# The first batch of a fused attention and ternary-FFN kernel, reordered on all engines, with nine constant matmuls ahead and a sixth opening bank

## Chip, cores and metric

The kernel runs on one core of one Trainium2 chip. The metric is device microseconds of one execution, the median over runs. In what follows PE is TensorE, DVE VectorE, ACT ScalarE, POOL GpSimd, and SP the queue of SyncE, which issues nearly all DMAs.

## The reference, cut to what matters

```python
# x, ctx_1024: (4, 1024, 512) f32;  L0_ffn_weight: (512, 512)
def xattn(Q, K):                       # Q = layernorm(x), K = ctx_1024
    scores = einsum('btd,bsd->bts', K, K) * tril(ones)
    return Q + einsum('bts,bsd->btd', scores, Q)

def ffn(x, weight):                    # x = layernorm(x)
    xq = quantize_activations(x @ H)   # 4 bits per row; H is the 512 Hadamard matrix / sqrt(512)
    wq = ternary_quantize(weight)      # per output row: scale * {-1, 0, 1}
    return einsum('bsi,oi->bso', xq, wq)

x = x + xattn(layernorm(x), ctx_1024)
x = x + ffn(layernorm(x), L0_ffn_weight)
```

## The kernel before

Each of the four batches has 8 tiles of 128 rows. K arrives transposed in 8 units of 128 x 512 (4 chunks of the 512 features, times 2 halves of the rows). Each unit is split into a rounded part and a rest (`kt_hi` by ACT, `kt_lo` by DVE or POOL); the same is done with the score blocks (`a_hi` by ACT, `a_lo` by DVE, from PSUM, scaled by the row's `rstd`) and with the centred rows of x (`x_hi` by ACT, `x_lo` by DVE), so that three f32r products (hi hi, hi lo, lo hi) stand for one exact one.

**Score blocks** (`ITEMS`, lines 34 and 35) are the pieces of K K^T on and above the diagonal, transposed: 12 per batch, each of up to 512 columns and 12 matmuls (`item`, L384), one PSUM bank each, three banks in turn. A block on the diagonal gets the layer norm's residual gain added to its diagonal (`add_diagonal`, DVE) and is masked after the split (`mask_item`, POOL). In the first batch the first EARLY = 5 blocks have banks of their own (`first_banks`, line 238: three item banks and the two Hadamard banks), and blocks 0 to 2 are computed chunk by chunk as K arrives (`first_items`, L394 to L401: nine matmuls per chunk).

**Attention** of tile i (`attention`, L418) takes 3(i+1) matmuls of 512 columns. It waits for the blocks' low parts, the masks, x_lo of tile i and the low part of uh of tile i-2, whose bank it writes. Then, for each tile: ACT copies the sum to z (`keep_z`) and sums squares (`square`); DVE makes sums and differences in place (`butterfly`); POOL makes z_rstd (`z_scale`); ACT and DVE write the f16 pair uh (`split_u`, L598 and L820); SP transposes it to ut by DMA; PE multiplies by the Hadamard signs (`hadamard`, 8 short matmuls, L442); DVE finds the row's maximum (`row_scale`); ACT rounds (`quantise`, `round_q`); SP transposes q to qt; PE does the FFN (`ffn`, 4 matmuls of 512 columns, L464, bank ps_ffn); DVE scales it to y (`scale_ffn`); POOL adds z (`add_z`, L1058); SP stores y.

**Weights** are prepared in the first batch only: ACT sums absolute values (`weight_sum`, L625), POOL makes scale and thresholds and compares (`below(k)`, L1060 to L1068, one row block each), DVE completes the ternary values (`ternary`, L850), SP transposes w_tern to w_t in two DMAs, ACT makes diagonals of the scales, PE spreads them to a row (`weight_row`, L472), and ACT copies that row.

**Order.** Every engine runs a list written out by hand in its `batch`; semaphores join the engines. An instruction that waits holds up everything behind it on its engine, and the same goes for the DMA issues on SP. On PE the first batch runs attention 0, block 5, block 6, block 7, attention 1, blocks 8 and 9, attention 2, Hadamard 0, block 10, attention 3, the weight row, Hadamard 1, block 11, attention 4, attention 5 with Hadamard 2 in it, then

```python
                    attention(b, 5, 6, 12)
                    pe.wait_ge(w_row_done, 1)
                    for k in range(2):
                        pe.wait_ge(wt_in[k], 16)
                    ffn(b, 0)
                    attention(b, 5, 12, 18)
                    ffn(b, 1)
                    hadamard(b, 3)
```

and from tile 6 on one FFN in each attention. Behind tile 7 come the first five blocks of the next batch, with FFNs and Hadamards between them. The other batches have an order of their own.

## Time and profile before

| | us |
|---|---|
| three runs | 280.29, 283.11, 283.14 (median 283.11) |
| profiled execution | 282.29 |
| its span, first to last instruction | 279.7 |
| PE busy | 265.0 (95%) |
| DVE busy | 204.3 (73%) |
| ACT busy | 182.6 (65%) |
| POOL busy | 165.5 (59%) |
| DMA moved | 39.30 MB, 56.2% of 16 engines |

Times within the profile are counted from the first instruction of the span. An interval in square brackets behind a row is the time for which the engine stood idle before it, and what ended that. The durations of matmuls overlap: the distance from one start to the next is what one costs. A number such as x4 means that many instructions in a row.

### The profile page before, as it was taken

How to read it: one execution, taken by the hardware profiler on the slowest of the kernel's cores; microseconds unless marked ns; L12 is line 12 of the kernel's file. 1: busy time of each engine (PE TensorE's matmuls, PEld its weight loads, DVE VectorE, ACT ScalarE, POOL GpSimd, SP SyncE). 2: the span in 40 equal slices, each digit the busy share in tenths (PEclk: the TensorE clock that was granted, in tenths of full speed). 3: DMA queues.
4: the chain of work that ended last, by engine and by line, in shares of the span. 5: the costliest groups of instructions: out<-in, count | busy, mean ns of one | idle time of the engine just before them, and what ended most of it. 6: DMA issues, size and time to landing. Idle time of an engine off the chain costs nothing.

```text
span 279.7 us, 4603 instructions
## 1 busy us (share of the span) xinstructions
PE 265.0 (95%) x1416; PEld 209.7 (75%) x1416; DVE 204.3 (73%) x426; ACT 182.6 (65%) x324; POOL 165.5 (59%) x359
## 2 busy tenths in 40 slices
PE   3999997899999999999999999999999999999983
PEld 2988886577778888667787888767777788778741
DVE  1777679786878767787786867879687776774484
ACT  3568579957646457868745556896645854976560
POOL 0589894496683464297685645277688526441165
PEclk9999999999999999999999999999999999999998
DMA  6990565655763981565751892655757226235434
GB/s 219 365 376 9 157 145 116 111 131 138 140 141 93 254 271 23 132 142 133 159 131 56 261 262 61 103 108 131 170 149 116 67 65 77 56 60 116 93 99 183
DMA packets 66024, 39.30 MB, mean 140 GB/s; under 512 B 52816, under 2 KB 53200, under 8 KB 66000
## 3 DMA queue, kind: packets, MB, share of 16 engines
q1 hardware_dynamic: 65424, 38.35, 56.2%
q10 hardware_dynamic: 576, 0.66, 0.7%
q8 instruction: 11, 0.18, 0.3%
q14 instruction: 13, 0.11, 0.1%
HBM read 18.02 MB, written 8.39 MB: 94 GB/s over the span
## 4 chain that ended last, share of the span: by engine, by line
PE 63%; POOL 10%; DMA 7%; ACT 6%; DVE 6%; issue 5%; SPq 1%; POOLq 0%; ACTq 0%; DVEq 0%
PE ps_att L418 26%; PE ps_item L384 23%; PE ps_had L442 7%; PE ps_ffn L464 7%; DMA qt<-q 3%; POOL w_below L1068 2%; DMA kt_raw<-ctx_dram 2%; DMA ut<-uh 2%; POOL y L1058 2%; ACT v L611 2%; DVE x_lo L804 1%; ACT uh L598 1%; POOL z_rstd L1053 1%; ACT x_hi L578 1%; ACT q L621 1%
## 5 line engine op out<-in xcount | busy, mean ns | idle before, releaser
L418 PE MATMUL ps_att<-x_hi,a_hi 128*128 128x512 f32 x144 | 58.5, 406 | 1.6 <-DVE x_lo L804 1.4
L1050 POOL TENSOR_SCALAR z_var<-z_sq 128x1 f32<-128x1 f32 x32 | 7.3, 228 | 85.9 <-ACT junk L590 85.3
L418 PE MATMUL ps_att<-x_hi,a_lo 128*128 128x512 f32 x144 | 57.7, 401 | 0.0
L418 PE MATMUL ps_att<-x_lo,a_hi 128*128 128x512 f32 x144 | 56.9, 395 | 0.0
L574 ACT ACTIVATE a_hi<-ps_item,rstd 128x512 fp32r<-128x512 f32 (+3 forms) x46 | 26.3, 577 | 39.8 <-DVE ps_item L782 31.3
L1058 POOL TENSOR_TENSOR y<-y,z 128x512 f32<-128x512 f32 x31 | 41.1, 1331 | 2.6 <-DVE y L845 2.6
L384 PE MATMUL ps_item<-kt_hi 128*128 128x512 f32 (+3 forms) x172 | 40.8, 359 | 0.0
L384 PE MATMUL ps_item<-kt_lo,kt_hi 128*128 128x512 f32 (+3 forms) x172 | 37.6, 340 | 0.0
L384 PE MATMUL ps_item<-kt_hi,kt_lo 128*128 128x512 f32 (+3 forms) x172 | 37.5, 340 | 0.0
L598 ACT ACTIVATE uh<-ps_att,z_rstd 128x512 f16<-128x512 f32 x32 | 22.0, 686 | 21.7 <-POOL z_rstd L1053 18.5
L789 DVE SCALAR_TENSOR_TENSOR a_lo<-ps_item,rstd,a_hi 128x512 fp32r<-128x512 f32 (+3 forms) x46 | 27.8, 609 | 9.5 <-ACT a_hi L574 9.1
L442 PE MATMUL ps_had<-had_h,ut 128*128 128x256 f16 x256 | 33.5, 274 | 0.9 <-ACT ut L603 0.7
L820 DVE SCALAR_TENSOR_TENSOR uh<-ps_att,z_rstd,uh 128x512 f16<-128x512 f32 x32 | 23.9, 748 | 12.5 <-ACT uh L598 12.0
L384 PEld LDWEIGHTS ps_item<-kt_hi 128*128 128x128 f32 x172 | 29.1, 189 | 4.8
L804 DVE SCALAR_TENSOR_TENSOR x_lo<-x_raw,mv,x_hi 128x512 fp32r<-128x512 f32 x32 | 26.5, 829 | 8.3 <-ACT x_hi L578 8.3
L418 PEld LDWEIGHTS ps_att<-x_hi,a_hi 128*128 128x128 f32 x144 | 27.1, 188 | 7.2 <-DVE a_lo L789 1.8
L845 DVE SCALAR_TENSOR_TENSOR y<-ps_ffn,h_top,w_row 128x512 f32<-128x512 f32 x28 | 21.0, 748 | 15.7 <-PE ps_ffn L464 15.6
L418 PEld LDWEIGHTS ps_att<-x_hi,a_lo 128*128 128x128 f32 x144 | 27.0, 188 | 6.5
L611 ACT ACTIVATE v<-ps_had,round_up,h_inv 128x512 f32<-128x512 f32 x32 | 24.8, 776 | 10.6 <-DVE h_inv L833 10.5
L384 PEld LDWEIGHTS ps_item<-kt_lo,kt_hi 128*128 128x128 f32 x172 | 29.0, 188 | 2.9
L442 PEld LDWEIGHTS ps_had<-had_h,ut 128*128 128x128 f16 x256 | 22.7, 98 | 11.2 <-issue 6.4
L384 PEld LDWEIGHTS ps_item<-kt_hi,kt_lo 128*128 128x128 f32 x172 | 28.9, 189 | 2.9
(81 smaller groups left out, 482.2 us busy)
## 6 DMA issues: line engine op xcount, KB each, us to landing
kt_raw<-ctx_dram SPq DMA_DIRECT2D x32, 256.0 KB, 5.3
x_raw<-x_dram SPq DMA_DIRECT2D x31, 256.0 KB, 3.2
out_dram<-y SPq DMA_DIRECT2D x31, 256.0 KB, 3.0
w_raw<-weight_dram SPq DMA_DIRECT2D x4, 256.0 KB, 7.5
ut<-uh SPq DMA_TRANSPOSE x31, 4.1
qt<-q SPq DMA_TRANSPOSE x30, 2.5
x_raw<-x_dram ACTq DMA_DIRECT2D x1, 256.0 KB, 3.6
out_dram<-y ACTq DMA_DIRECT2D x1, 256.0 KB, 2.1
```

Source lines behind the costliest of these rows:

```text
L384: last = nc.tensor.matmul(ps, l[:, c, P * j:P * j + P], r[:, c, first:end], start=(n_step == 0), stop=(n_step == len(steps) - 1))
L418: last = nc.tensor.matmul(ps_att[i % 2][:], l[:, at:at + P], r[:, j, :], start=(n == 0), stop=(n == 3 * i + 2))
L442: last = nc.tensor.matmul(had_bank(b, i)[:, out_cols], ut[:, i % 2, NC * part + 2 * half + c, :], had_h[:, c, :], start=(c == 0 and part = ...
L464: last = nc.tensor.matmul(ffn_bank(b, i)[:], qt[:, i % QT_RING, c, :], w_t[:, c::NC, :], start=(c == 0), stop=(c == NC - 1))
L574: nc.scalar.activation(hi, ps, ACT.Copy, scale=rstd[:, j:j + 1]).then_inc(item_hi, 1)
L598: nc.scalar.activation(uh[:, i % 2, 0, :], ps_att[i % 2][:], ACT.Copy, scale=z_rstd[:, i:i + 1]).then_inc(uh_hi_done, 1)
L611: nc.scalar.activation(v[:], had_bank(b, i)[:], ACT.Identity, bias=round_up[:], scale=h_inv[:, i:i + 1]).then_inc(v_done, 1)
L789: nc.vector.scalar_tensor_tensor(out=lo, in0=ps, scalar=rstd[:, j:j + 1], in1=f32(hi), op0=ALU.mult, op1=ALU.subtract).then_inc(item_lo, 1)
L804: nc.vector.scalar_tensor_tensor(out=x_lo[:, i, :], in0=x_raw[:, i, :], scalar=mv[:, i, 0:1], in1=f32(x_hi[:, i, :]), op0=ALU.subtract, op ...
L820: nc.vector.scalar_tensor_tensor(out=uh[:, i % 2, 1, :], in0=ps_att[i % 2][:], scalar=z_rstd[:, i:i + 1], in1=uh[:, i % 2, 0, :], op0=ALU. ...
L845: nc.vector.scalar_tensor_tensor(out=to, in0=ffn_bank(b, i)[:], scalar=h_top[:, i:i + 1], in1=w_row[:], op0=ALU.mult, op1=ALU.mult).then_i ...
L1058: nc.gpsimd.tensor_tensor(y[:, i % 4, :], y[:, i % 4, :], z[:, (NT * b + i) % RING, :], ALU.add).then_inc(y_done, 1)
```

## The change

On PE, nine matmuls of a constant tile come first (`wake`), whose result nobody reads, the first batch has six opening banks, block 5 moves ahead of attention 0, block 3 starts by chunk, blocks 10 and 11 move behind attentions 3 and 4, and the FFNs start in tile 6, two per tile. The other engines' lists for the first batch follow that order. POOL makes all scales and thresholds of the weights in three instructions instead of twelve, one compare in each of its first four steps, and one instruction less per `norm` (in every batch). In every batch the third and second group of a block's matmuls change places. The other batches' lists stay.

```diff
-EARLY = 5
+EARLY = 6
+WAKE = 9
-FIRST_FREE = {5: 1, 6: 2, 7: 3}
+FIRST_FREE = {6: 2, 7: 3, 8: 1}
...
-        first_banks = [*ps_item, *ps_had]
+        first_banks = [*ps_item, *ps_had, ps_ffn]
```

SP, `batch`:

```diff
-                        transpose_q(b, 2)
-                    if s >= (5 if b == 0 else 2) and not (last and s == NT - 2):
+                    if b == 0 and 5 <= s <= 6:
+                        transpose_q(b, s - 3)
+                    if s >= (6 if b == 0 else 2) and not (last and s == NT - 2):
                         transpose_q(b, s - 2)
...
-                    if s >= 4 and not held(b, s - 4):
+                    if b == 0 and s >= 6:
+                        store(b, 2 * s - 12)
+                        store(b, 2 * s - 11)
+                    elif b and s >= 4 and not held(b, s - 4):
                         store(b, s - 4)
```

PE, `item` and the new `wake`:

```diff
+                by_chunk = at_start and k == 3
-                if end > HALF:
+                if end > HALF and not by_chunk:
                     pe.wait_ge(kt_lo_done[1], NC * b + NC)
-                steps = [... for l, r in ((kt_hi, kt_hi), (kt_hi, kt_lo), (kt_lo, kt_hi)) ...]
+                steps = [... for l, r in ((kt_hi, kt_hi), (kt_lo, kt_hi), (kt_hi, kt_lo)) ...]
                 for n_step, (c, l, r) in enumerate(steps):
+                    if by_chunk and n_step < NC:
+                        pe.wait_ge(kt_hi_done, NC + c + 1)
+                    if by_chunk and n_step == 2 * NC:
+                        pe.wait_ge(kt_lo_done[1], NC)
...
+            def wake():
+                pe.wait_ge(wake_set, 1)
+                for _ in range(WAKE):
+                    nc.tensor.matmul(ps_ffn[:], w_tern[:, 0, 0:P], w_tern[:, 0, :], start=True, stop=True)
```

PE, `weight_row`:

```diff
                 pe.wait_ge(w_diag_done, NC)
+                pe.wait_ge(item_lo, EARLY)
```

PE, `batch`, what the first batch now runs:

```diff
                 if first:
+                    attention(b, 3, 0, 12)
+                    item(b, 10)
                     weight_row()
+                    hadamard(b, 1)
+                    attention(b, 4, 0, 15)
+                    item(b, 11)
...
                     attention(b, 5, 0, 6)
                     hadamard(b, 2)
-                    attention(b, 5, 6, 12)
+                    attention(b, 5, 6, 18)
+                    hadamard(b, 3)
                     pe.wait_ge(w_row_done, 1)
...
+                    if first:
+                        attention(b, i, 0, 2 * i - 8)
+                        if i == 6:
+                            for k in range(2):
+                                pe.wait_ge(wt_in[k], 16)
+                        ffn(b, 2 * i - 12)
+                        attention(b, i, 2 * i - 8, 2 * i + 3)
+                        ffn(b, 2 * i - 11)
+                        attention(b, i, 2 * i + 3, 3 * i + 3)
```

PE, at the start:

```diff
+            wake()
             first_items()
             item(0, 3)
             item(0, 4)
+            item(0, 5)
```

ACT, first batch, behind the weight diagonals, the order is now: split_u 2, keep_z 3, square 3, centre_hi 5, quantise and round 0, item 10, split_u 3, the copy of the weight row, quantise and round 1, keep_z 4, square 4, item 11, centre_hi 6, split_u 4, the narrow identities.

DVE, first batch, behind centre_lo 4, the order is now: split_u 2, row_scale 0, butterfly 3, add_diagonal 10, centre_lo 5, ternary 1, split_item 10, split_u 3, row_scale 1, ternary 2, butterfly 4, add_diagonal 11, split_item 11, ternary 3, centre_lo 6, split_u 4, the statistics of the next batch's tile 0.

DVE, from tile 4 on, around butterfly, row scale and the low part of uh (for tile 4 butterfly and uh have moved ahead):

```diff
+                    if first and i == 5:
+                        scale_ffn(b, 0)
...
+                    if first and i == 6:
+                        scale_ffn(b, 2 * i - 10)
...
+                    if first and 5 <= i <= 6:
+                        scale_ffn(b, 2 * i - 9)
```

DVE, its first instruction:

```diff
+            nc.vector.memset(w_tern[:, 0, :], 1.0).then_inc(wake_set, 1)
```

POOL, `norm`, `thresholds` and `below`:

```diff
-                nc.gpsimd.tensor_tensor(std[:, at], var_eps[:, at], rstd[:, at], ALU.mult).then_inc(std_done, 1)
-                pool.wait_ge(std_done, NT * b + i + 1)
-                nc.gpsimd.tensor_tensor(gain[:, at], std[:, at], one[:], ALU.add).then_inc(gain_done, 1)
+                nc.gpsimd.tensor_scalar(gain[:, at], var_eps[:, at], rstd[:, at], 1.0, ALU.mult, ALU.add).then_inc(gain_done, 1)
...
+            def thresholds():
+                pool.wait_ge(w_abs_done, NC)
+                nc.gpsimd.tensor_scalar(w_scale[:], w_abs[:], 1.0 / D, QMIN, ALU.mult, ALU.max).then_inc(w_scale_done, 1)
...
             def below(k):
-                pool.wait_ge(w_abs_done, k + 1)
...
+                pool.wait_ge(w_thr_done, 2)
                 nc.gpsimd.tensor_scalar(w_below[:, k, :], w_raw[:, k, :], w_nthr[:, at], None, ALU.is_lt).then_inc(w_below_done, 1)
```

POOL, `batch` (and `below(0)` no longer stands ahead of `norm(0, 4)`):

```diff
                     if first and s == 0:
-                        below(1)
-                        below(2)
+                        thresholds()
                     if 1 <= s < 5:
                         mask_item(b, s + 7)
-                    if first and s == 1:
-                        below(3)
-                    if s >= 4 and not held(b, s - 4):
+                    if first and s < NC:
+                        below(s)
+                    if first and 5 <= s <= 6:
+                        add_z(b, 2 * s - 10)
+                        add_z(b, 2 * s - 9)
+                    elif not first and s >= 4 and not held(b, s - 4):
                         add_z(b, s - 4)
```

## Rows read from the trace of the kernel before

**Rows 1.** Busy time by stage: stretch, its length, PE, PEld, DVE, ACT, POOL, clock, DMA.

```profile
14.00:80.00 66.00, 63.31 (x341) 50.85 (x339) 52.21 (x113) 46.99 (x94) 49.50 (x115) 1.00 0.61 149
80.00:150.00 70.00, 69.44 (x376) 54.57 (x374) 52.56 (x110) 47.06 (x81) 44.62 (x91) 1.00 0.59 145
```

**Rows 2.** Timeline of the opening: start us, us, engine line op, tiles, count.

```profile
4.88 1.33 PE L394 MATMUL ps_item<-kt_hi 128*128 128x512 f32 x3 [4.88 <-ACT kt_hi L565]
...
7.93 1.16 PE L394 MATMUL ps_item<-kt_hi 128*128 128x512 f32 x3
...
8.31 0.69 DVE L773 TENSOR_TENSOR kt_lo<-kt_raw,kt_hi 128x512 fp32r<-128x512 f32 x1 [0.24 <-ACT kt_hi L565]
...
10.81 0.76 PE L394 MATMUL ps_item<-kt_hi 128*128 128x512 f32 x3
...
12.45 0.69 PE L394 MATMUL ps_item<-kt_hi 128*128 128x512 f32 x3
...
14.03 1.09 PE L384 MATMUL ps_had<-kt_hi 128*128 128x512 f32 x4
```

**Rows 3.** Timeline of PE around the three holes of the first batch.

```profile
35.60 0.73 PE L384 MATMUL ps_item<-kt_hi 128*128 128x256 f32 x4
...
37.42 0.47 PE L418 MATMUL ps_att<-x_hi,a_hi 128*128 128x512 f32 x1
...
46.60 0.39 PE L418 MATMUL ps_att<-x_hi,a_lo 128*128 128x512 f32 x1
...
48.41 0.47 PE L418 MATMUL ps_att<-x_hi,a_hi 128*128 128x512 f32 x1 [1.42 <-DVE x_lo L804]
...
51.91 0.40 PE L418 MATMUL ps_att<-x_hi,a_lo 128*128 128x512 f32 x1
...
53.44 1.02 PE L464 MATMUL ps_ffn<-w_t,qt 128*128 128x512 bf16 x4 [1.12 <-issue]
...
54.11 0.59 PE L418 MATMUL ps_att<-x_hi,a_hi 128*128 128x512 f32 x1
...
54.53 0.40 PE L418 MATMUL ps_att<-x_lo,a_hi 128*128 128x512 f32 x1
...
71.24 0.94 PE L384 MATMUL ps_item<-kt_hi 128*128 128x512 f32 x3
```

**Rows 4.** Timeline of ACT, DVE and POOL ahead of tile 3's x_lo.

```profile
23.21 0.19 ACT L625 ACTIVATION_READ_ACCUMULATOR w_below<-w_raw 128x1 f32 x1
...
29.90 1.59 POOL L1068 TENSOR_SCALAR w_below<-w_raw,w_nthr 128x512 bf16<-128x512 f32 x1
...
32.35 1.58 POOL L1068 TENSOR_SCALAR w_below<-w_raw,w_nthr 128x512 bf16<-128x512 f32 x1
...
34.29 0.57 POOL L1053 TENSOR_TENSOR z_rstd<-z_var,minus_half 128x1 f32<-128x1 f32 x1
...
34.89 0.69 ACT L598 ACTIVATE uh<-ps_att,z_rstd 128x512 f16<-128x512 f32 x1 [2.64 <-POOL z_rstd L1053]
...
36.28 0.89 DVE L804 SCALAR_TENSOR_TENSOR x_lo<-x_raw,mv,x_hi 128x512 fp32r<-128x512 f32 x1
...
38.38 2.13 POOL L1068 TENSOR_SCALAR w_below<-w_raw,w_nthr 128x512 bf16<-128x512 f32 x1
```

**Rows 5.** Timeline of SP's queue at the second transpose of w_tern.

```profile
49.51 1.23 SPq L308 DMA_TRANSPOSE w_t<-w_tern  x1
```

**Rows 6.** The tile w_t: its transposes from issue to landing.

```profile
DMA to landing us min/median/max: 3.4/3.5/3.7
```

**Rows 7.** The tile ut: its transposes from issue to landing.

```profile
DMA to landing us min/median/max: 3.1/4.1/7.4
```

**Rows 8.** Groups of the page: line, tiles, shapes, count, busy us, mean ns, idle before.

```profile
L598 ACT ACTIVATE uh<-ps_att,z_rstd 128x512 f16<-128x512 f32 x32 | 22.0, 686 | 21.7 <-POOL z_rstd L1053 18.5
...
L820 DVE SCALAR_TENSOR_TENSOR uh<-ps_att,z_rstd,uh 128x512 f16<-128x512 f32 x32 | 23.9, 748 | 12.5 <-ACT uh L598 12.0
...
L804 DVE SCALAR_TENSOR_TENSOR x_lo<-x_raw,mv,x_hi 128x512 fp32r<-128x512 f32 x32 | 26.5, 829 | 8.3 <-ACT x_hi L578 8.3
```

More of the change, by code:

```diff
@@ L108, in build @@
         minus_half = sb("minus_half", [P, 1])
-        one = sb("one", [P, 1])
         round_up = sb("round_up", [P, 1])
@@ L381, in item @@
                     pe.wait_ge(item_lo, FIRST_FREE.get(k, k - IB + 1) if at_start else NI * b + k - IB + 1)
[L382 removed]
+                steps = [(c, l, r) for l, r in ((kt_hi, kt_hi), (kt_lo, kt_hi), (kt_hi, kt_lo)) for c in range(NC)]
                 for n_step, (c, l, r) in enumerate(steps):
+                    if by_chunk and n_step < NC:
+                        pe.wait_ge(kt_hi_done, NC + c + 1)
+                    if by_chunk and n_step == 2 * NC:
+                        pe.wait_ge(kt_lo_done[1], NC)
                     last = nc.tensor.matmul(ps, l[:, c, P * j:P * j + P], r[:, c, first:end],
@@ L476, in batch @@
                 first = b == 0
-                attention(b, 0, 0, 3)
-                item(b, 5)
+                if not first:
+                    attention(b, 0, 0, 3)
+                    item(b, 5)
+                else:
+                    attention(b, 0, 0, 3)
                 item(b, 6)
@@ L697, in batch @@
                     square(b, 3)
-                item(b, 11)
-                split_u(b, 3)
-                quantise(b, 1)
-                round_q(b, 1)
-                centre_hi(b, 6)
                 if first:
+                    split_u(b, 3)
                     copy_w_row()
-                if first:
-                    narrow_identities()
+                    quantise(b, 1)
+                    round_q(b, 1)
+                    keep_z(b, 4)
+                    square(b, 4)
+                    item(b, 11)
+                    centre_hi(b, 6)
+                    split_u(b, 4)
+                    narrow_identities()
+                else:
+                    item(b, 11)
+                    split_u(b, 3)
+                    quantise(b, 1)
+                    round_q(b, 1)
+                    centre_hi(b, 6)
                 for i in range(4, NT):
@@ L713, in batch @@
                         quantise(b, i - 2)
-                    keep_z(b, i)
-                    square(b, i)
+                    if not (first and i == 4):
+                        keep_z(b, i)
+                        square(b, i)
                     if last and i == NT - 1:
@@ L721, in batch @@
                         centre_hi(b + 1, 0)
-                    split_u(b, i)
+                    if not (first and i == 4):
+                        split_u(b, i)
                     if not (last and i == NT - 1):
@@ L857, in ahead @@
                     mean_variance(b, i)
-                elif i < NT + EARLY and not last:
+                elif i < NT + STATS_AHEAD and not last:
                     statistics(b + 1, i - NT)
@@ L925, in batch @@
                 else:
-                    centre_lo(b, 5)
                     ternary(2)
+                    butterfly(b, 4)
+                    add_diagonal(b, 11)
+                    split_item(b, 11)
                     ternary(3)
+                    centre_lo(b, 6)
+                    split_u(b, 4)
                     ahead(b, STATS_AHEAD + 3, last)
-                centre_lo(b, 6)
+                if not first:
+                    centre_lo(b, 6)
                 for i in range(4, NT - 1 if last else NT):
-                    butterfly(b, i)
+                    if first and i == 5:
+                        scale_ffn(b, 0)
+                    if not (first and i == 4):
+                        butterfly(b, i)
                     row_scale(b, i - 2)
-                    if first and i == 4:
-                        scale_ffn(b, 0)
-                    elif i < NT - 1 and not held(b, i - 3):
+                    if first and i == 6:
+                        scale_ffn(b, 2 * i - 10)
+                    elif not first and i < NT - 1 and not held(b, i - 3):
                         scale_ffn(b, i - 3)
-                    split_u(b, i)
+                    if not (first and i == 4):
+                        split_u(b, i)
+                    if first and 5 <= i <= 6:
+                        scale_ffn(b, 2 * i - 9)
                     if i == NT - 1 and not last:
                         add_diagonal(b + 1, 0)
-                    if i == NT - 1 or first and i == 4:
+                    if i == NT - 1:
                         scale_ffn(b, i - 3)
@@ L1128, in _ @@
             mask_item(0, 2)
-            below(0)
             norm(0, 4)
```

73 lines of the change are left out of this document (36 added, 37 removed).

## The prediction

> **What bounds the kernel now.** I read the busy time by stage first. From 80 us on, TensorE is busy 69.44 of 70 us [rows 1]: the later batches can't absorb anything, and whatever the first batch gains or loses reaches the end one to one. The last 10 us are a tail that the diff doesn't touch. Between 14 and 80 us TensorE is busy 63.31 of 66 us [rows 1]. So the timeline of the first batch decides, and I read there the start of each matmul against the one before it; a busy time overlaps its successor, the distance of two starts doesn't.
>
> Two things are lost there. First, the clock. TensorE begins at 4.88 us, when the first converted chunk of K is there. One chunk of the opening (nine matmuls, 3 x (512+384+256) columns) takes 10.81 - 7.93 = 2.88 us before 10.81 and 14.03 - 12.45 = 1.58 us after 12.45 [rows 2]. That is the 1.2 and the 2.4 GHz level (the view's clock column says 1.00 for both stretches, so I go by the pitch); the engine had worked 10.81 - 4.88 = 5.93 us without a gap when its clock rose. Second, three holes: the attention of tile 3 starts 0.3 us late behind block 10, that of tile 5 starts at 48.41 after a matmul begun at 46.60 (pitch 0.23, so a hole of 1.58 us, released by x_lo), and FFN 0 starts at 53.44 after one begun at 51.91 (hole 1.30 us) [rows 3].
>
> **The change part by part.** Sum against the profiled execution: span 279.7 us, time 282.29 us, 2.6 us around it. The three timed runs have a median of 283.11, so the profiled one is 0.8 under it. A difference of 1%, 2.8 us, is about what a measurement of this kernel tells from none.
>
> *Wake-up matmuls.* VectorE's first instruction is now a fill of 512 columns. The engines issue from 0.7 us on; with 0.2 to 0.4 us for the fill, TensorE starts at about 1.1. Nine matmuls of 512 columns at the low level, at (2.88/3456) x 512 = 0.43 us each [rows 2], end at 5.0: 0.1 us behind the 4.88 at which the first real one could start. The time is otherwise empty, the bank (ps_ffn) and w_tern are used later, and VectorE waits until 4.87 anyway. The price is 0.1 us. The trace doesn't show when the clock rises after such work. Bounds: at once by 5.0 us, or not before 10.9 as now. I take the nearest row: 5.9 us after the start of gapless work, so 7.0. Then 2.0 us of the opening run at half speed where 5.93 did: 1.0 us lost instead of 2.95, a gain of 1.95 - 0.1 = 1.85 us. With the rise at 5.0 it is 2.6 (the first chunk then waits a little for K's low part), with none it is -0.1. K's low part of the fourth chunk is ready at 8.31 + 0.69 = 9.0 [rows 2], before the fourth chunk begins (10.6) in every case.
>
> The Trainium skill (TensorE: Matmul & The Clock Gate, section "Part 1: The HAM clock gate") says that the low clock is the default and activity releases it, and also that the same kernel shows different numbers of cold matmuls from run to run. The first half agrees with the two pitches above; the second speaks against a sharp number and no single profile can show it.
>
> *Block 5 in a sixth bank, block 3 chunk by chunk.* Block 5 now runs ahead of attention 0. It costs the same 12 matmuls; attention 0 and block 6 need only the low parts of items 0 and 1 (done at 15.6 and 18.0 now) and come at about 18.9. ps_ffn is next needed by the row sum, which has a wait for it that is met 10 us earlier. Block 3's new waits are met: K's second half is complete at 12.7, its use comes at about 14. The other order of a block's steps and the 12 matmuls are the same work. Zero.
>
> *Attention 3 ahead of block 10.* This takes away the cover of attention 3, so its inputs count. Now x_lo of tile 3 is written at 36.28 to 37.17, because VectorE waited for ScalarE's uh (34.89), that for GpSimd's z_rstd (34.29), and GpSimd was in two weight compares (29.90 and 32.35, 1.59 us each) [rows 4]. In the new order one compare stands there. Z_rstd of tile 1 begins at 34.29 less 32.35 - 29.90 = 2.45 for the second compare with its scalings, less 0.7 for compare 0, which no longer stands ahead of the statistics of tile 4, less 2 x 0.27 for two shortened gains: 30.6 (adding up GpSimd's instructions from the mask of block 4 on, I get 30.2). It ends 0.5 later, at 30.9. ScalarE has block 8's high part behind it by 31.0, then uh 31.0 to 31.7; VectorE, behind diagonal 9 until 32.0, does uh to 32.7 and x_lo 3 to 33.5 (0.69, 0.75 and 0.83 us) [rows 8]. TensorE ends Hadamard 0 at 35.60 [rows 3] less 1.85 = 33.75: no wait, 0.25 us of slack. With the clock up at 5.0 it would be there at 33.0 and wait 0.5, so the clock's extra gain is half lost here. The 0.3 us hole at 37.42 is gone: total up to the end of block 10, 2.15 us (bounds 0.2 and 2.4).
>
> *Block 11 behind attention 4, x_lo 5 earlier on VectorE.* x_lo of tile 5 was written at 47.41 behind block 11's low part. It now stands behind butterfly 3, at about 40.2; attention 5 wants it at 44.5. I checked the other inputs in the same way: uh of tile 3 at 42.2, mask of block 9 at 37.4. The hole of 1.58 us goes and nothing is late in its place for 2 us.
>
> *FFN 0 and 1 moved into tile 6.* FFN 0 waited for the second transpose of the ternary weights: issued at 49.51, when VectorE had just ended ternary 3, landed 3.5 us later at 53.0 [rows 5, 6]. Now work that needs no weights stands there: 12 attention matmuls, Hadamard 3, 4 matmuls of attention 6. TensorE asks for FFN 0 at 51.4. Ternary 3 is behind block 11's low part on VectorE: block 11 done 44.5, but butterfly 4 waits for z (ScalarE after round 1, 45.3), then diagonal, high part, low part 47.2, ternary 47.9, landing 51.5. So of 1.30 us about 0.2 stays.
>
> *Two FFNs per slot.* The number of FFNs up to batch 1 is unchanged. Four instead of three cut into an attention; the matmul behind an FFN has a pitch of 54.53 - 54.11 = 0.42 instead of 0.23 [rows 3]: 0.19 us more. On VectorE, the scaling of FFN 0 now stands ahead of butterfly 5; behind it are row scale 3, uh 5 and FFN 1's scaling. My walk: FFN 0 done 52.3; ScalarE gets to z of tile 5 at 53.8 (behind two conversions of K), VectorE's butterfly runs 54.5 to 55.4 (FFN 0's scaling ended at 54.1, so z holds it, not the scaling), row scale 3 to 56.4, z_rstd 5 to 56.2, ScalarE's uh to 56.9, VectorE's to 57.6. Attention 7 wants it at 58.1: slack 0.5. It depends on FFN 0, so a late FFN 0 shifts both. Transpose 6 on SP's queue stands behind q 4, one x load and two stores: issued 66.9, landing 4.1 us later in the median [rows 7], at 71.0, wanted by Hadamard 6 at about 72 (the longest of the 31 took 7.4; that one would cost 2 us here, where it now has 2 us of room). Stores 0 to 3 come later; the scaling of FFN 4 needs store 0 landed at about 70, just when FFN 4 ends. For the waits that such slacks hide badly I set 0 to 0.6 us and take 0.3.
>
> *GpSimd's joint scalings and shorter gain.* One wait for all four sums of weights instead of four waits; the last sum is done at 23.4 [rows 4], the wait stands at 27.5. Zero on TensorE.
>
> Sum: 2.15 + 1.58 + 1.30 - 0.2 - 0.2 - 0.3 = 4.3 us. 282.29 - 4.3 = 278.0; from the median 283.11, 278.8. I forecast **278.4**.
>
> The Trainium skill (SBUF — State Buffer, section "Who interferes with whom") has a rule against this change: a VectorE instruction with two SBUF inputs and a GpSimd instruction that reads SBUF lock each other out. The trace agrees: the compare at 38.38 took 2.13 us instead of 1.59, beside a ternary step and an x_lo [rows 4]. If compare 0 met that too, x_lo 3 would be 0.5 us later, the wait at attention 3 0.3, and the result 278.7: inside the forecast.
>
> **The rivals.**
> *The clock rises no earlier (14%).* TensorE arrives at attention 3 at 35.7, all inputs are there, and later ones have 2 us more slack: 0.3 - 0.1 + 1.58 + 1.30 - 0.2 = 2.9, so 279.4 to 280.2; I say 280.1. For it: only one profile shows a rise, and it was late. Against: the rise followed work, not a date that the data set.
> *The helpers are the pace (13%).* Uh, x_lo and z of ScalarE, VectorE and GpSimd have slacks of 0.2 to 0.5 at attention 3 and 7 in my walk, while VectorE is busy 52.21 of 66 us [rows 1]. If they are 1 us late at both, the gain is 4.3 - 1.7 = 2.6: 280.6. Against: they are late only by waiting, which the new order shortens.
> *More than forecast (9%).* Clock up by 5, no small waits: 2.4 + 2.88 - 0.2 = 5.1, so 277.0 to 277.6.
> *Slower (3%).* One wait on GpSimd for all four sums of weights now holds back compare 0, z_rstd 1 and the mask of block 8, and with it attention 3, which nothing covers. Each us beyond 27.5 costs one; at 27.5 + 4.3 = 31.8 the gain is gone. It needs the last sum at 31.8 instead of 23.4, say a weight load 9.5 us late: 284.2. Against: the loads are issued by 9.4 and nothing new is ahead of them.
> My forecast has 61%.
>
> **How the numbers follow.** The range is 276.5 to 280.9: from "more than forecast" less 0.5 for the spread of runs (280.29 to 283.14 for one kernel) to just above the pace of the helpers; it leaves out most of the slower case and the edges of the others. Faster by over 1% is below 280.3: my forecast (0.61, of it 0.58), "more" 0.09, the clock case 0.11, a third of the helpers' case 0.05, together 0.83. Slower 0.03, within 1% the rest, 0.14.
>
> **What would show it.** Nine ps_ffn matmuls from about 1.1 us at a pitch of 0.43; a chunk pitch of 1.6 us from about 7 us; block 3 at about 12.2 instead of 14.03. Attention 3 right behind Hadamard 0 at 33.5 to 33.9. No hole ahead of attention 5; FFN 0 at about 51.6 with a hole under 0.4 us. The first block of batch 1 at 66 to 67 instead of 71.24 [rows 3]. I am wrong if the opening keeps its 2.88 us chunks up to 10.8, if attention 3 or 7 starts over 0.5 us late on x_lo or uh, or if holes appear after 80 us that aren't there now.

## The result, and the profile after

The changed kernel takes 278.75 us (median of 11 runs, 278.38 to 280.72), the kernel before 281.66 us (11 runs, 280.29 to 284.08). The ratio is 0.990, with a 95% interval of 0.988 to 0.993: 2.7 us faster by the ratio, 2.9 by the medians. A second series of the same kernel gave 0.990 (0.987 to 0.992). The profiled execution has a span of 277.0 us instead of 279.7.

The stages after, by the columns of [rows 1]:

```profile
14.00:80.00 66.00, 63.90 (x343) 51.09 (x341) 55.75 (x115) 49.23 (x96) 49.66 (x100) 1.00 0.60 153
80.00:150.00 70.00, 69.42 (x379) 54.68 (x378) 53.69 (x113) 45.71 (x80) 41.72 (x80) 1.00 0.60 142
```

From 80 us on TensorE is as full as before. VectorE has more to do between 14 and 80 us (55.75 us instead of 52.21), since more of the same work falls into the stretch. The opening, by the columns of [rows 2], with the first high part of a score block (a_hi, ACT) as the last row:

```profile
1.44 4.02 PE L400 MATMUL ps_ffn<-w_tern 128*128 128x512 bf16 x9 [1.44 <-DVE w_tern L1045]
...
4.90 1.37 PE L408 MATMUL ps_item<-kt_hi 128*128 128x512 f32 x3
...
7.16 0.70 PE L408 MATMUL ps_item<-kt_hi 128*128 128x512 f32 x3
...
8.73 0.69 PE L408 MATMUL ps_item<-kt_hi 128*128 128x512 f32 x3
...
11.89 1.10 PE L392 MATMUL ps_had<-kt_hi 128*128 128x512 f32 x4
...
14.34 0.69 ACT L603 ACTIVATE a_hi<-ps_item,rstd 128x512 fp32r<-128x512 f32 x1 [1.01 <-DVE ps_item L823]
```

The nine matmuls begin at 1.44, the first real one at 4.90, and from about 6 us the opening runs at the high clock level: a chunk takes 8.73 - 7.16 = 1.57 us instead of 2.88. Block 3 starts at 11.89, 2.14 us earlier than in [rows 2]. Yet the first a_hi comes at 14.34; in the kernel before it came at 14.16. The helpers (VectorE, ScalarE and GpSimd, which prepare what TensorE reads) didn't become earlier.

The holes of the first batch after, with the helpers' instructions that end them, in order of time (they answer to [rows 3 to 5]):

```profile
31.00 0.57 POOL L1111 TENSOR_TENSOR z_rstd<-z_var,minus_half 128x1 f32<-128x1 f32 x1
...
33.11 1.01 DVE L845 SCALAR_TENSOR_TENSOR x_lo<-x_raw,mv,x_hi 128x512 fp32r<-128x512 f32 x1
...
34.37 0.47 PE L432 MATMUL ps_att<-x_hi,a_hi 128*128 128x512 f32 x1 [0.68 <-DVE x_lo L845]
...
41.49 0.96 POOL L1111 TENSOR_TENSOR z_rstd<-z_var,minus_half 128x1 f32<-128x1 f32 x1
...
45.11 0.45 PE L432 MATMUL ps_att<-x_hi,a_hi 128*128 128x512 f32 x1
...
48.95 0.74 DVE L891 SCALAR_TENSOR_TENSOR w_tern<-w_raw,w_thr,w_below 128x512 bf16<-128x512 f32 x1
...
49.73 1.23 SPq L307 DMA_TRANSPOSE w_t<-w_tern  x1
...
51.94 0.39 PE L432 MATMUL ps_att<-x_hi,a_hi 128*128 128x512 f32 x1
...
53.11 1.02 PE L478 MATMUL ps_ffn<-w_t,qt 128*128 128x512 bf16 x4 [0.78 <-issue]
...
53.90 1.75 POOL L1094 TENSOR_TENSOR kt_lo<-kt_raw,kt_hi 128x512 fp32r<-128x512 f32 x1
...
54.42 1.78 DVE L814 TENSOR_TENSOR kt_lo<-kt_raw,kt_hi 128x512 fp32r<-128x512 f32 x1
...
56.12 0.74 DVE L886 SCALAR_TENSOR_TENSOR y<-ps_ffn,h_top,w_row 128x512 f32<-128x512 f32 x1
...
57.01 1.02 PE L478 MATMUL ps_ffn<-w_t,qt 128*128 128x512 bf16 x4 [0.34 <-DVE y L886]
...
68.24 1.17 PE L392 MATMUL ps_item<-kt_hi 128*128 128x512 f32 x4
```

Attention 3 now has a hole of its own: TensorE was through with the Hadamard before it at 33.5, x_lo 3 came at 34.12, and the hole is 0.84 us by the starts (0.68 as the view counts it; the expectations of e1 and e4 say 0.93, counted from nearer the last start before it). Attention 5 follows without a hole at 45.11. FFN 0 starts 1.17 us behind the matmul of 51.94, whose share is 0.23: a hole of 0.94 us. FFN 1 has one of 0.50 us. The first block of batch 1 starts at 68.24 instead of 71.24 [rows 3]: 3.0 us, of which 2.7 reach the end.

### The profile page after: what moved, and what is told of

Same layout as the page of the kernel before. It is cut to its first block, busy times and chain, and to the rows that moved or that the text cites. A ratio compares the mean times of both kernels' runs of the same rounds, so it can differ in the third digit from the quotient of the medians.

```text
span 277.0 us, 4580 instructions
## 1 busy us (share of the span) xinstructions
PE 266.6 (96%) x1425; PEld 208.8 (75%) x1425; DVE 207.0 (75%) x427; ACT 182.6 (66%) x324; POOL 160.2 (58%) x317
## 4 chain that ended last, share of the span: by engine, by line
PE 59%; DVE 12%; POOL 10%; DMA 6%; ACT 6%; issue 4%; SPq 1%; POOLq 0%; ACTq 0%; DVEq 0%
PE ps_item L392 23%; PE ps_att L432 23%; PE ps_ffn L478 7%; PE ps_had L456 6%; DMA qt<-q 4%; DMA kt_raw<-ctx_dram 2%; POOL y L1116 2%; DVE bn L835 2%; ACT v L640 2%; POOL w_below L1128 2%; DVE x_lo L845 2%; DVE kt_lo L814 2%; POOL z_rstd L1111 1%; DVE a_lo L830 1%; ACT q L650 1%
## 5 line engine op out<-in xcount | busy, mean ns | idle before, releaser
L603 ACT ACTIVATE a_hi<-ps_item,rstd 128x512 fp32r<-128x512 f32 (+3 forms) x45 | 25.6, 575 | 39.8 <-DVE ps_item L823 32.1
L1116 POOL TENSOR_TENSOR y<-y,z 128x512 f32<-128x512 f32 x31 | 42.4, 1373 | 2.5 <-DVE y L886 2.5
L392 PE MATMUL ps_item<-kt_hi 128*128 128x512 f32 (+3 forms) x168 | 39.5, 357 | 0.0
L392 PE MATMUL ps_item<-kt_hi,kt_lo 128*128 128x512 f32 (+3 forms) x168 | 36.5, 339 | 0.0
L392 PE MATMUL ps_item<-kt_lo,kt_hi 128*128 128x512 f32 (+3 forms) x168 | 36.5, 339 | 0.0
L830 DVE SCALAR_TENSOR_TENSOR a_lo<-ps_item,rstd,a_hi 128x512 fp32r<-128x512 f32 (+3 forms) x45 | 27.0, 606 | 10.1 <-ACT a_hi L603 9.7
L456 PE MATMUL ps_had<-had_h,ut 128*128 128x256 f16 x256 | 33.5, 274 | 0.7 <-ACT ut L632 0.7
L845 DVE SCALAR_TENSOR_TENSOR x_lo<-x_raw,mv,x_hi 128x512 fp32r<-128x512 f32 x32 | 27.4, 856 | 8.3 <-ACT x_hi L607 8.3
L392 PEld LDWEIGHTS ps_item<-kt_hi 128*128 128x128 f32 x168 | 28.5, 189 | 4.7
L478 PE MATMUL ps_ffn<-w_t,qt 128*128 128x512 bf16 x112 | 29.0, 381 | 2.4 <-DMA qt<-q 1.3
L432 PEld LDWEIGHTS ps_att<-x_lo,a_hi 128*128 128x128 f32 x144 | 27.1, 189 | 4.9
```

The source lines that it names most:

```text
L392: last = nc.tensor.matmul(ps, l[:, c, P * j:P * j + P], r[:, c, first:end], start=(n_step == 0), stop=(n_step == len(steps) - 1))
L432: last = nc.tensor.matmul(ps_att[i % 2][:], l[:, at:at + P], r[:, j, :], start=(n == 0), stop=(n == 3 * i + 2))
L456: last = nc.tensor.matmul(had_bank(b, i)[:, out_cols], ut[:, i % 2, NC * part + 2 * half + c, :], had_h[:, c, :], start=(c == 0 and part = ...
L478: last = nc.tensor.matmul(ffn_bank(b, i)[:], qt[:, i % QT_RING, c, :], w_t[:, c::NC, :], start=(c == 0), stop=(c == NC - 1))
L603: nc.scalar.activation(hi, ps, ACT.Copy, scale=rstd[:, j:j + 1]).then_inc(item_hi, 1)
L830: nc.vector.scalar_tensor_tensor(out=lo, in0=ps, scalar=rstd[:, j:j + 1], in1=f32(hi), op0=ALU.mult, op1=ALU.subtract).then_inc(item_lo, 1)
```

## The experiments

All kernels of one series ran on one chip and share their runs of the kernel before. "Changed" is a series of its own; e1 to e4, e5 to e9, and e10 to e12 with "changed, again" are three more. Between series I go by the ratios. The landing of K's later chunks differs from run to run, so the first a_hi falls between 13.90 and 15.23 us in these profiles, and all that hangs on the helpers moves with it. To compare single profiles I therefore also give the start of batch 1's first block less the start of the first a_hi, called *the first batch* below.

| kernel | time ratio to before (95%) | block 3 | attention 3 | FFN 0 | first batch |
|---|---|---|---|---|---|
| before | 1 | 14.03 | 37.42 | 53.44 | 57.08 |
| changed | 0.990 (0.988 to 0.993) | 11.89 | 34.37 | 53.11 | 53.90 |
| changed, again | 0.990 (0.987 to 0.992) | 12.16 | 34.07 | 52.79 | 53.94 |
| e1 no wake | 0.992 (0.990 to 0.995) | 12.96 | 34.53 | 53.21 | 54.18 |
| e2 wake only | 1.000 (0.998 to 1.002) | 13.93 | 38.43 | 54.01 | 56.61 |
| e3 ternary early | 0.991 (0.987 to 0.994) | 12.30 | 35.26 | 52.90 | 53.62 |
| e4 x_lo 3 early | 0.992 (0.989 to 0.995) | 12.40 | 33.96 | 53.52 | 54.21 |
| e5 scaling first | 0.992 (0.989 to 0.995) | 11.60 | 33.98 | 52.69 | 53.54 |
| e6 three moves | 0.990 (0.986 to 0.994) | 12.07 | 33.63 | 51.76 | 53.51 |
| e8 four moves | 0.983 (0.979 to 0.987) | 11.71 | 33.58 | 51.23 | 52.73 |
| e9 four, no wake | 0.989 (0.985 to 0.994) | 13.39 | 34.96 | 52.63 | 53.15 |
| e10 old GpSimd list | 1.003 (1.001 to 1.005) | 12.21 | 36.95 | 56.19 | 57.11 |
| e11 new GpSimd list alone | 0.991 (0.988 to 0.994) | 14.16 | 37.24 | 51.42 | 54.54 |
| e12 five moves | 0.988 (0.986 to 0.991) | 12.17 | 34.34 | 52.02 | 53.01 |

My first theory (A) after the result: the clock's gain is swallowed by waits behind it, and the holes at attention 3 and FFN 0 hold the rest back. Theory B, that of the prediction: the gains of the parts add.

**e1, the changed kernel without the nine matmuls.**

```diff
-WAKE = 9
+WAKE = 0
```

The fill on VectorE and TensorE's wait for it stay.

> The changed kernel with the nine constant matmuls taken out, all else the same. Theory A (the clock's gain is swallowed by waits behind it): block 3 starts at 13.7 to 14.0 us instead of 11.89, Hadamard 0 ends 1.9 to 2.1 us later, but the hole of 0.93 us ahead of attention 3 closes and FFN 0, which waits for the weights' second transpose, still starts at 53.0 to 53.4. The time is 0 to 0.5 us longer than the changed kernel's, ratio to the kernel before about 0.991. Theory B (the gains add): the time is 1.9 to 2.2 us longer than the changed kernel's, ratio about 0.998.

```profile
53.21 1.02 PE L478 MATMUL ps_ffn<-w_t,qt 128*128 128x512 bf16 x4 [0.77 <-issue]
...
68.35 1.17 PE L392 MATMUL ps_item<-kt_hi 128*128 128x512 f32 x4
```

FFN 0 and the first block of batch 1 start within 0.11 us of where they start with the matmuls (53.11, 68.24). In this execution the clock rose earlier than in that of the kernel before (at 8.44 us instead of 10.94, by the clock record in the traces), so only 1.07 us was at stake in block 3. Of it 0.17 us is left at attention 3 (34.53 against 34.37): x_lo 3 started at 33.07 us, as with the matmuls (33.11), and TensorE came later but didn't wait. The profile is theory A's. The time is 0.9 us longer by the medians (279.67 against 278.75) and 0.6 by the ratios, whose intervals overlap: that is over A's 0 to 0.5 us, and B's would be about 1.1 us with the 1.07 at stake here. So the times don't decide between the two in this kernel.

**e2, the kernel before with the nine matmuls only.**

```diff
+            nc.vector.memset(w_tern[:, 0, :], 1.0).then_inc(wake_set, 1)
...
+            wake()
             first_items()
```

> The kernel before with only the fill and the nine constant matmuls added. Theory A: block 3 starts at about 11.9 instead of 14.03, but x_lo of tile 3 still ends at 37.2, so attention 3 still starts at 37.4 behind a hole of 2.3 us, and the time is that of the kernel before, ratio 0.998 to 1.001. Theory B: 2.1 us come through to the end, ratio 0.992 to 0.993.

```profile
13.93 1.16 PE L385 MATMUL ps_had<-kt_hi 128*128 128x512 f32 x4 [1.27 <-DVE kt_lo L781]
...
15.23 0.69 ACT L582 ACTIVATE a_hi<-ps_item,rstd 128x512 fp32r<-128x512 f32 x1 [1.19 <-DVE ps_item L790]
...
38.43 0.47 PE L425 MATMUL ps_att<-x_hi,a_hi 128*128 128x512 f32 x1 [1.20 <-DVE x_lo L812]
...
71.84 1.17 PE L385 MATMUL ps_item<-kt_hi 128*128 128x512 f32 x4
```

The first a_hi was 1.07 us later than in the profile of before, and attention 3 was 1.01 us later: it moved with the helpers. Block 3 wasn't even early (13.93): the opening ran at the high level from 7.23 us, but K's fourth chunk was converted at 8.99 us instead of 7.66, and TensorE waited 1.27 us for the low parts of K's second half. So this profile doesn't try the theories; the ratio over 12 runs does. It is 1.000, at most 0.7 us either way: by itself the wake-up is worth nothing that can be told in the kernel before.

**e3 and e4, single holes closed.** e3 moves the last ternary step into an idle time of VectorE; e4 puts x_lo 3 where the statistics of tile 7 stood.

```diff
                     ternary(2)
+                    ternary(3)
                     butterfly(b, 4)
...
                     split_item(b, 11)
-                    ternary(3)
```

> The changed kernel with VectorE's ternary(3) moved right behind ternary(2), into its idle time at 45.6 to 47.1 us. Theory A (the late FFN 0 is what holds the first batch): the last part of w_tern is done at about 46.3 instead of 49.7, its transpose lands by 50.5, the hole of 0.94 us ahead of FFN 0 is gone, and the time is 0.6 to 1.0 us shorter than the changed kernel's. Rival C (the pace is uh and x_lo of the later tiles): attention 7 or FFN 1 waits that much longer, and less than 0.3 us comes through.

```profile
15.22 0.69 ACT L603 ACTIVATE a_hi<-ps_item,rstd 128x512 fp32r<-128x512 f32 x1 [1.01 <-DVE ps_item L823]
...
57.58 1.02 PE L478 MATMUL ps_ffn<-w_t,qt 128*128 128x512 bf16 x4 [1.10 <-DVE y L886]
```

FFN 0's hole closed, as theory A said, and FFN 1's grew from 0.50 to 1.26 us, on VectorE's scaling. Of 0.94 us about 0.3 came through by the first batch, nothing that can be told by the time: rival C. (The hole ahead of attention 3 was 1.28 us here, with the first a_hi at 15.22.)

```diff
                     add_diagonal(b, 8)
-                    ahead(b, STATS_AHEAD + 2, last)
+                    centre_lo(b, 3)
                     split_item(b, 8)
                     add_diagonal(b, 9)
                     split_u(b, 1)
-                    centre_lo(b, 3)
+                    ahead(b, STATS_AHEAD + 2, last)
```

> The changed kernel with x_lo of tile 3 moved ahead of block 8's low part on VectorE, in the place of the statistics of tile 7, which go behind uh 1. The hole of 0.93 us ahead of attention 3 shrinks to 0.0 to 0.3. Theory A (everything ahead of FFN 0 is swallowed there): FFN 0 still starts at 52.8 to 53.4, and the time is within 0.3 us of the changed kernel's. Theory B (gains add): 0.6 to 0.9 us shorter.

```profile
51.62 0.47 PE L432 MATMUL ps_att<-x_hi,a_hi 128*128 128x512 f32 x1 [0.77 <-DVE uh L861]
```

Attention 3's hole closed; a hole of 0.92 us ahead of attention 6 took its place, on uh. FFN 0 kept its 0.91, and the first batch took 54.21 us, 0.3 more. So I formed theory D: one lateness of the helpers shows at whichever PE instruction asks next.

**e5, the scaling of FFN 0 ahead of a split of K on VectorE.**

```diff
                         centre_lo(b, 7)
+                        if first:
+                            scale_ffn(b, 0)
                     if not last:
                         for n in UNITS[i]:
```

> The changed kernel with the scaling of FFN 0 on VectorE moved ahead of the split of K's unit 1 (1.78 us when it met GpSimd's split). Theory D (in the stretch from 47 to 60 us VectorE's list is the pace, and PE's holes ahead of FFN 0, FFN 1 and attention 7 are one lateness that shows at different places): the hole of 0.50 us ahead of FFN 1 is gone, 0.3 to 0.6 us come through to the first block of batch 1, counted from the first a_hi: 53.3 to 53.6 us instead of 53.9. Rival: uh 5 is then late for attention 7 by the same amount and nothing comes through.

The hole ahead of FFN 1 went, the first batch took 53.54 us (0.36 less), and the time shows nothing (the ratio's interval overlaps the changed kernel's).

**e6, the three moves together.**

> The changed kernel with three moves on VectorE: ternary(3) early, x_lo 3 early, FFN 0's scaling ahead of the split of K. Theory D: each move alone only shifted the hole; together the holes ahead of attention 3, FFN 0 and FFN 1 are all under 0.3 us, the first block of batch 1 comes 52.2 to 53.0 us behind the first a_hi instead of 53.9, and the time is 0.9 to 1.7 us below the changed kernel's. Rival: the chain through z_rstd 3 (GpSimd) and uh 3 holds attention 6, gain under 0.5 us.

The first batch took 53.51 us. The holes ahead of attention 3, FFN 0 and FFN 1 were gone, but 0.40 us appeared ahead of attention 6 and 0.66 ahead of attention 7, both on uh. The gain of 0.4 us is the rival's, and theory D in its form "VectorE's list is the pace" fell: three repairs on VectorE together bring no more than e5's one.

**e8 and e9, one move on GpSimd besides.**

```diff
                     z_scale(b, s)
+                    if first and s == 3:
+                        below(2)
...
-                    if first and s < NC:
+                    if first and s in (0, 1, 3):
                         below(s)
```

> The kernel of e6 with one move more: GpSimd's compare of the third weight block goes behind the z_rstd of tile 3. If GpSimd's chain is what is left ahead of attention 6, z_rstd 3 ends about 1.3 us earlier, uh 4 0.5 to 0.9 us earlier, and the first block of batch 1 comes another 0.3 to 0.8 us earlier than in e6. Rival: ternary(2) and ternary(3) then wait for their compares, hold up VectorE, and the gain is zero or a loss of up to 0.5 us.

```profile
14.13 0.69 ACT L603 ACTIVATE a_hi<-ps_item,rstd 128x512 fp32r<-128x512 f32 x1 [1.01 <-DVE ps_item L823]
...
46.45 0.49 DVE L854 SCALAR_TENSOR_TENSOR ps_att<-ps_att,mv,z 128x256 f32<-128x256 f32 x1 [0.53 <-ACT z L615]
...
51.23 1.04 PE L478 MATMUL ps_ffn<-w_t,qt 128*128 128x512 bf16 x4
...
58.43 0.47 PE L432 MATMUL ps_att<-x_hi,a_hi 128*128 128x512 f32 x1 [0.47 <-DVE uh L861]
...
66.86 1.17 PE L392 MATMUL ps_item<-kt_hi 128*128 128x512 f32 x4
```

The first batch took 52.73 us, 0.78 less than in e6, and the time is 277.29 us (five runs, 276.65 to 277.76): ratio 0.983, the only kernel of the study below the changed one with intervals that don't meet. All five runs are shorter than every run of e6 (277.91 to 280.38, median 279.23; its profile is of the shortest). Behind the compare's move z_rstd 3 started at 39.80 instead of e6's 41.39 and butterfly 4 at 46.45 instead of 47.01, although the first a_hi was 0.23 us later. What is left is 0.62 us ahead of attention 7 and 0.25 ahead of FFN 3.

e9 is the same kernel without the nine matmuls:

> The kernel of e8 without the nine constant matmuls. Theory A, taken further (the clock's gain is worth what the slack behind it lets through): with the hole ahead of attention 3 closed, the wake-up is worth more than in the changed kernel: 0.6 to 1.8 us longer than e8. Rival (TensorE is never the pace in the first 50 us, the helpers' chain from K's landing is): at most 0.3 us longer.

By the first batch 0.42 us, by the medians 1.65 us (278.94 against 277.29). The intervals of the two ratios overlap, but they share the runs of the kernel before; taken directly, five of e9's six runs are longer than every run of e8, and the profile is of the sixth (277.71). So 0.42 us is the low figure. The rival's "at most 0.3" missed, and the expected 0.6 to 1.8 fits the times and not the profile: with the holes ahead of it closed, the wake-up is worth something, whose size stays open between 0.4 and 1.7 us.

**e10 and e11, GpSimd's list by itself.** Since the one move on GpSimd did more than three on VectorE, I took GpSimd's new work on the weights out (e10), and put it alone into the kernel before (e11, the same edit the other way round). The shorter gain in `norm` stays in e10 and isn't in e11.

```diff
                     if first and s == 0:
-                        thresholds()
+                        below(1)
+                        below(2)
...
-                    if first and s < NC:
-                        below(s)
+                    if first and s == 1:
+                        below(3)
...
+            below(0)
             norm(0, 4)
```

> The changed kernel with GpSimd's work on the weights put back as it was: scales and thresholds per row block, compare 0 ahead of the norm of tile 4, compares 1 and 2 ahead of z_rstd 1, compare 3 behind the mask of block 8. If GpSimd's list is what allows attention 3 ahead of block 10: x_lo 3 ends about 20.3 to 22.8 us behind the first a_hi (now 19.8), the hole ahead of attention 3 is 2.5 to 4 us instead of 0.84, part of it comes back since z_rstd 2 and 3 have no compare ahead of them, and the time is 0.8 to 2.5 us longer than the changed kernel's, ratio 0.993 to 0.999. Rival (the order on PE, ACT and DVE carries the gain by itself): within 0.5 us of the changed kernel.

```profile
29.57 1.59 POOL L1126 TENSOR_SCALAR w_below<-w_raw,w_nthr 128x512 bf16<-128x512 f32 x1
...
32.03 1.58 POOL L1126 TENSOR_SCALAR w_below<-w_raw,w_nthr 128x512 bf16<-128x512 f32 x1
...
33.96 0.57 POOL L1111 TENSOR_TENSOR z_rstd<-z_var,minus_half 128x1 f32<-128x1 f32 x1
...
35.95 0.74 DVE L845 SCALAR_TENSOR_TENSOR x_lo<-x_raw,mv,x_hi 128x512 fp32r<-128x512 f32 x1
...
36.95 0.47 PE L432 MATMUL ps_att<-x_hi,a_hi 128*128 128x512 f32 x1 [2.94 <-DVE x_lo L845]
...
38.49 0.63 PE L432 MATMUL ps_att<-x_lo,a_hi 128*128 128x512 f32 x1
38.92 0.63 PE L432 MATMUL ps_att<-x_hi,a_lo 128*128 128x512 f32 x1
```

Two compares stand ahead of z_rstd 1 again, x_lo 3 is written up to 36.69, and attention 3, with no block 10 before it, has a hole of 3.11 us. The first batch takes 57.11 us, the kernel before 57.08. The time is 0.3% over the kernel before: the new order on PE, ACT and DVE, the sixth bank and the wake-up together gain nothing without GpSimd's list. It is 3.8 us behind the changed kernel in the same series (282.71 against 278.92), more than the 0.8 to 2.5 that I had expected.

The hole came out as expected (2.5 to 4 us), but it has a second price that I had no term for: behind it the granted clock fell. By the columns of [rows 1]:

```profile
38.00:39.00 1.00, 1.00 (x4) 0.74 (x3) 1.00 (x3) 0.93 (x4) 1.00 (x1) 0.50 0.84 133
```

From 37.3 to 40.7 us the clock is 0.50, the 1.2 GHz level, and a matmul of 512 columns costs 0.43 us (38.92 less 38.49) instead of 0.23. From the start of attention 3 to that of attention 4 TensorE took 7.52 us, in the changed kernel of the same series 5.95 for the same work: 1.57 us are the clock's. Part of them was made up, since e10 has no hole ahead of FFN 0. It wasn't this execution alone: the mean granted clock of e10's twelve runs is 0.984 to 0.996 (on average 0.991), that of the kernel before in the series 0.995 to 1.000. So e10 shows that the new order without GpSimd's list gains nothing, and not that its parts are worth nothing: they may gain up to 1.6 us more where the clock doesn't fall.

> The kernel before with only GpSimd's new work on the weights (joint scales and thresholds, one compare in each of the first four steps). x_lo 3 ends 2 to 3 us earlier, but attention 3 was only 0.3 us late behind block 10, so no more than 0.3 us can come through there; the holes ahead of attention 5 (1.58) and FFN 0 (1.30) stay, as x_lo 5 and ternary 3 hang on VectorE's order. Ratio 0.997 to 1.001. Rival: the whole first batch moves with GpSimd, ratio 0.992 to 0.995.

```profile
14.68 0.69 ACT L574 ACTIVATE a_hi<-ps_item,rstd 128x512 fp32r<-128x512 f32 x1 [1.18 <-DVE ps_item L782]
...
34.02 0.87 DVE L804 SCALAR_TENSOR_TENSOR x_lo<-x_raw,mv,x_hi 128x512 fp32r<-128x512 f32 x1
...
35.19 1.58 POOL L1070 TENSOR_SCALAR w_below<-w_raw,w_nthr 128x512 bf16<-128x512 f32 x1
...
37.52 0.57 POOL L1053 TENSOR_TENSOR z_rstd<-z_var,minus_half 128x1 f32<-128x1 f32 x1
...
45.56 0.74 DVE L804 SCALAR_TENSOR_TENSOR x_lo<-x_raw,mv,x_hi 128x512 fp32r<-128x512 f32 x1
...
51.42 1.02 PE L464 MATMUL ps_ffn<-w_t,qt 128*128 128x512 bf16 x4 [0.95 <-issue]
...
69.22 1.17 PE L384 MATMUL ps_item<-kt_hi 128*128 128x512 f32 x4
```

My expectation was wrong and its rival right: ratio 0.991. Attention 3 starts where it did (block 10 still stands ahead of it), but there is no hole ahead of attention 5 any more, and FFN 0 starts at 51.42 instead of 53.44, behind a hole of 1.11 us (before 1.30). The time, 279.15 us, is 0.2 us from the changed kernel's in the same series: by the times nothing can be told of what the rest of the change adds, by the first batch 0.6 us (54.54 against 53.94; e11's profile is of its longest run). The reason is in the kernel before, in rows that I had not followed:

```profile
14.16 0.69 ACT L574 ACTIVATE a_hi<-ps_item,rstd 128x512 fp32r<-128x512 f32 x1 [1.18 <-DVE ps_item L782]
...
40.86 0.57 POOL L1053 TENSOR_TENSOR z_rstd<-z_var,minus_half 128x1 f32<-128x1 f32 x1
...
41.47 0.69 ACT L598 ACTIVATE uh<-ps_att,z_rstd 128x512 f16<-128x512 f32 x1 [1.55 <-POOL z_rstd L1053]
...
45.53 0.35 ACT L574 ACTIVATE a_hi<-ps_item,rstd 128x128 fp32r<-128x128 f32 x1
...
47.41 0.74 DVE L804 SCALAR_TENSOR_TENSOR x_lo<-x_raw,mv,x_hi 128x512 fp32r<-128x512 f32 x1
```

ScalarE waited 1.55 us for z_rstd 2, behind the fourth compare (the one at 38.38 in [rows 4]). From 41.47 on its list ran without a pause to block 11's high part at 45.53, and x_lo 5 followed its low part on VectorE at 47.41. So by these rows the hole ahead of attention 5 hung on GpSimd's compares ahead of z_rstd 2. In e11 z_rstd 2 starts at 37.52, counted from the first a_hi 3.86 us earlier, and x_lo 5 at 45.56, 2.37 us earlier.

**e12, a fifth move.** ScalarE makes z 5 ahead of two conversions of K, and VectorE splits K's unit 1 later.

> The kernel of e8 with a fifth move: ScalarE makes z and the squares of tile 5 ahead of the conversions of K's units 2 and 3, and VectorE splits K's unit 1 behind uh 5. The last hole of e8's first batch, 0.62 us ahead of attention 7 on uh 5, goes, with the 0.25 ahead of FFN 3: first block of batch 1 at 52.0 to 52.3 us behind the first a_hi instead of 52.7, time 0.4 to 0.9 us below e8's. Rival: the splits of K that stand later now hold up the uh and z of tile 6, gain under 0.2.

```profile
34.34 0.47 PE L432 MATMUL ps_att<-x_hi,a_hi 128*128 128x512 f32 x1 [0.36 <-POOL a_hi L1107]
...
64.60 1.02 PE L478 MATMUL ps_ffn<-w_t,qt 128*128 128x512 bf16 x4 [0.80 <-DVE y L889]
```

The hole ahead of attention 7 went, and 0.96 us appeared ahead of FFN 3, on VectorE's scaling of FFN 2. The first batch took 53.01 us, no less than e8's 52.73, and the time (278.28 us, ratio 0.988 against e8's 0.983 of another series) isn't better than e8's: the rival. Attention 3 now waited 0.36 us for a mask on GpSimd, so GpSimd is what it waits for here too.

**The changed kernel again**, for the comparison within a series:

> The changed kernel itself once more, on the same chip and in the same rounds as e10 to e12, so that these can be compared with it directly. Ratio 0.988 to 0.993, first block of batch 1 at 53.7 to 54.1 us behind the first a_hi; the absolute start of attention 3 moves with the landing of K's fourth chunk.

It gave what was expected (ratio 0.990, first batch 53.94); the hole ahead of attention 3 was 0.28 us here instead of 0.84, with the first a_hi 0.32 us earlier.

## Why the prediction was right, and where it wasn't

The time (278.4 predicted, 278.75 measured) and the direction were right. The gain was not: 4.3 us predicted, 2.9 measured by the medians and 2.7 by the ratio and the spans. That the number still came within 0.4 us is luck: the forecast started from about 282.7 (between 282.29 and 283.11), 1.0 us over the 281.66 that eleven runs gave, and took off 1.4 us too much. The profiled execution before also had 2.6 us around its span, which the prediction carried over; the one after has 1.8. The interval of the ratio lies on both sides of 1%, so "faster by over 1%" at 0.83 was too sure. Of the prediction's own signs of being wrong one came: attention 3 over 0.5 us late on x_lo (0.84 us). FFN 0's hole was 0.94 us and not under 0.4, and the first block of batch 1 came at 68.24 and not at 66 to 67.

- *Wake-up matmuls, 1.85 us.* The opening was 2.14 us earlier, somewhat more than said, since the clock rose at 5.96 us and not at 7.0. Little of it reached the end: 0.1 us in e1's profile (0.6 to 0.9 by its times), 0.000 in e2's ratio. The step that failed is "no wait, 0.25 us of slack" at attention 3. x_lo 3 came at 34.12 instead of 33.5. It didn't move with the opening (e1: 33.07 against 33.11), so the clock only moves TensorE's arrival at a wait.
- *Attention 3 ahead of block 10, 0.3 us.* The sum up to block 10's end was 2.15; by the profile it is 40.27 (block 10 and attention 3 done before, 37.42 plus 2.85) less 38.62 = 1.65. z_rstd 1 ended at 31.57 instead of 30.9 (the 30.6 of the sum and 0.5 are 31.1), because GpSimd waited for the statistics of tile 4 and so compare 0's removal gave nothing, and x_lo 3 itself took 1.01 us.
- *The hole ahead of attention 5, 1.58 us.* It went entirely. The reason given, x_lo 5's place on VectorE, wasn't needed: e11 keeps the old place and has no hole. What moved it there is GpSimd's list, by the rows above through z_rstd 2.
- *FFN 0, 1.30 less 0.2.* 0.94 us stayed instead of 0.2. Ternary 3 ended at 49.69 instead of 47.9. My walk had z_rstd 3 with no collision; it started at 41.49 and took 0.96 us instead of 0.57.
- *FFN 1.* 0.50 us that I hadn't seen: VectorE's and GpSimd's splits of K met and took 1.78 and 1.75 us, with the scaling of FFN 0 behind. I had set 0.3 for all such waits; they came to 0.5 in the first batch and 0.3 behind it. With the terms as measured the first batch adds up: 1.65 + 1.58 + 0.36 - 0.50, less the prediction's 0.2 for a fourth FFN inside an attention, are 2.9 us, and the first block of batch 1 came 3.0 us earlier.
- *GpSimd's joint scalings and compares, "Zero on TensorE".* This is the step that failed as an account: alone it is worth 2.5 of the 3.2 us of the first batch and, by the times, nearly the whole gain (e11: 0.991 against 0.990). The rest of the change is worth about 0.6 us of the first batch on top of it, and nothing without it (e10, where the fall of the clock is part of the loss). I had counted the moved compare only where the next instruction on PE asked for it, not along ScalarE's list two tiles on.
- The rival "the helpers are the pace" (13%, 2.6 us of gain) comes nearest to what happened. It had the gain and attention 3, but attention 7 wasn't late; FFN 0 and FFN 1 were. "The clock rises no earlier" didn't happen, nor did the slower one. Two sums of the rivals are off: a gain of 2.6 gives 279.7 to 280.5 by the two bases and not 280.6, one of 5.1 gives 277.2 to 278.0 and not 277.0 to 277.6.

Not separated: the joint thresholds against the compares' places (e11 has both; e8's move of one compare is the only one tried by itself). That the lateness moves between holes is shown by e3, e4, e6 and e12; which single chain sets e8's pace is open.

## What to carry to other kernels

In a kernel whose engines run hand-written lists, a hole on the busiest engine is ended by the last wait, but is caused by whatever held that list up before: follow its idle time back over two or three engines and tiles before pricing an edit. Time saved ahead of such a wait is worth only the slack up to it, so earlier matmuls brought nothing by themselves (e2) and closed single holes 0.4 us at most (e3 to e5), while spreading GpSimd's 1.6 us compares so that its 0.6 us scales come sooner brought 0.9% (e11). Work that covers a wait can be moved only once the wait is gone: the same order on PE without GpSimd's new list was slower than the kernel before (e10), and TensorE's idle 3.1 us there cost its clock as well. And what is worth nothing ahead of a wait can gain once the wait is gone: the same nine matmuls were worth 0.4 us or more in e8.
